# Attention 1 with V and O joined, normalisations moved to ScalarE, and a mixture routed in three groups

**Profiler page.** The page is one execution under the profiler, slowest core; times in us unless marked ns, Lnnn a source line. Parts: engine busy times, 40 slices in busy tenths (PEclk is TensorE's granted clock), DMA queues, the critical chain, the costliest instruction groups (busy, mean ns, idle before and its releaser), DMA issues.

```text
span 893.5 us, 16831 instructions
## 1 busy us (share of the span) xinstructions
PE 697.2 (78%) x4743; PEld 643.1 (72%) x4744; DVE 498.7 (56%) x1397; ACT 408.7 (46%) x948; POOL 361.1 (40%) x438
## 2 busy tenths in 40 slices
PE   5988786792466778663557689989899999979995
PEld 4777665682466767562446578989899999979995
DVE  2777886610344556442688874445257655664653
ACT  2434332230343544432243344546476766754762
POOL 1333536773233545433133360066125433452333
PEclk9999996696788999988678898989999999989998
DMA  7500001285332545345223102135255262563432
GB/s 210 176 13 24 12 12 38 94 304 189 96 120 90 161 123 155 115 138 197 64 82 95 60 30 84 48 135 187 87 136 138 47 148 38 147 178 94 99 52 23
DMA packets 66429, 94.72 MB, mean 106 GB/s; under 512 B 6885, under 2 KB 56793, under 8 KB 66137
## 3 DMA queue, kind: packets, MB, share of 16 engines
q1 hardware_dynamic: 46905, 49.32, 18.4%
q0 software_dynamic: 17312, 42.87, 17.2%
q10 hardware_dynamic: 2176, 2.10, 0.7%
HBM read 60.73 MB, written 33.54 MB: 106 GB/s over the span
## 4 chain that ended last, share of the span: by engine, by line
PE 43%; DVE 13%; DMA 10%; POOL 7%; issue 7%; ACT 3%; SPq 2%; DVEq 1%; POOLq 0%; ACTq 0%
PE YY L923 17%; PE bank L913 14%; DMA XG<-xr 6%; POOL xr L542 5%; PE YY L857 4%; PE bank L676 3%; PE bank L849 2%; DVE X L1702 2%; DMA yt<-Y,IDX 1%; POOL rstd L508 1%; DVE st L1334 1%; DMA W1S<-in_L_ffn_ew 1%; SPq L314 1%; DMA G<-yt 1%; ACT hF L1169 1%
## 5 line engine op out<-in xcount | busy, mean ns | idle before, releaser
L498 POOL TENSOR_TENSOR rest<-mhalf 128x1 f32<-128x1 f32 x127 | 50.2, 396 | 248.2 <-DVE Y L1787 121.2
L1216 ACT ACTIVATE hH<-bank,BCOL 128x256 fp32r<-128x256 f32 x216 | 109.2, 505 | 82.4 <-PE bank L913 60.6
L1720 DVE TENSOR_TENSOR hL<-hF,hH 128x256 fp32r<-128x256 f32 x216 | 89.5, 429 | 67.2 <-ACT hF L1216 65.5
L1216 ACT ACTIVATE hF<-bank,BCOL 128x256 f32<-128x256 f32 x216 | 110.3, 511 | 0.0
L542 POOL DMA_INDIRECT xr<-XNR,POSI x80 | 80.8, 1010 | 31.7 <-issue 23.4
L508 POOL TENSOR_TENSOR rstd<-ve,mhalf 128x2 f32<-128x2 f32 x48 | 34.6, 725 | 138.4 <-DVE ve L1345 83.0
L913 PE MATMUL bank<-xgH,even_w1h 128*128 128x256 f32 x288 | 81.9, 292 | 7.9 <-ACT hF L1216 7.6
L676 PE MATMUL bank<-ident,XG 128*128 128x128 f32 x212 | 36.8, 301 | 64.9 <-DMA XG<-xr 64.9
L913 PE MATMUL bank<-xgH,even_w1l 128*128 128x256 f32 x288 | 80.6, 288 | 0.0
L923 PE MATMUL YY<-even_w2h,hH 128*128 128x256 f32 x288 | 77.7, 294 | 0.0
L676 PEld LDWEIGHTS bank<-ident,XG 128*128 128x128 f32 x212 | 25.9, 152 | 70.0 <-DMA XG<-xr 70.0
(11 more groups left out here) (256 smaller groups left out, 1991.6 us busy)
## 6 DMA issues: line engine op xcount, KB each, us to landing
XG<-xr SPq DMA_DIRECT2D x53, 272.0 KB, 2.9
W1S<-in_L_ffn_ew POOLq DMA_DIRECT2D x8, 1024.0 KB, 9.2
W2S<-in_L_ffn_ew POOLq DMA_DIRECT2D x8, 1024.0 KB, 6.6
xr<-PAD SPq DMA_DIRECT2D x23, 272.0 KB, 4.4
G<-yt SPq DMA_DIRECT2D x24, 256.0 KB, 3.7
CTXS<-in_ctx SPq DMA_DIRECT2D x16, 256.0 KB, 2.7
W1S<-in_L_ffn_eW SPq DMA_DIRECT2D x15, 256.0 KB, 3.0
W2S<-in_L_ffn_eW SPq DMA_DIRECT2D x15, 256.0 KB, 3.4
```

Of the source, the lines that this page charges most:

```text
L498: return pool.tensor_tensor(rest[:, cell:cell + 1], mhalf[:, 0:1], mhalf[:, 0:1], ALU.add)
L1216: return act.activation(dst, pH[hc % m.hidden][:, 0:BLK], ACT.Relu, bias=cols(L + "sb1", q * m.HC + hc))
L1720: dve.tensor_tensor(hL[:, hc, :], hF[:, hc % m.hidden, :], hH[:, hc, :].bitcast(F32), ALU.subtract).then_inc(f["hL"], 1)
```

**Timings so far.**

| what | value |
|---|---|
| median of 3 runs | 896.8 us |
| the profiled execution's own time | 895.41 us |
| its span in the profile | 893.5 us |
| TensorE busy | 697.2 us (78%) |
| VectorE busy | 498.7 us (56%) |
| ScalarE busy | 408.7 us (46%) |
| GpSimd busy | 361.1 us (40%) |

**Reference program.**

```python
x = x + tanh(g_xattn[0]) * attention1(layernorm(x), ctx, mask)
x = x + tanh(g_ffn[0])   * mixture1(layernorm(x))    # 15 experts, 3 of them for each row
x = x + tanh(g_xattn[1]) * attention2(layernorm(x), ctx)
x = x + tanh(g_ffn[1])   * mixture2(layernorm(x))    # 8 experts, 2 of them for each row

# attention1
q, k, v = Q @ Wq + bq, K @ Wk + bk, V @ Wv + bv
w = softmax(where(mask == 0, -1e9, q @ k.T / 16))
out = layernorm((w @ v) @ Wo + bo) * g0 + beta0
# attention2: softmax(q @ k.T / 4) @ ctx, with q = rows and k = v = ctx, no weights
# mixture1
shared = relu(x @ sW1 + sb1) @ sW2 + sb2             # hidden 256
p, i = top_k(softmax(x @ router_W + router_b), 3)
routed = sum over the 3 of p * (relu(x @ eW1[i] + eb1[i]) @ eW2[i] + eb2[i])
# mixture2: hidden 1024, root mean square norm of x first, sigmoid router,
# top 2 with normalised weights, else the same
```

**Modification.** Attention 1: `WM` = Wv Wo is computed once, and bv Wo is added to bo, so that weights times `ctx WM` is already the output. V's bias, the `aT` copy and the second projection go. The mask is one table of plus and minus limits, used with a minimum on the raw scores. ScalarE normalises as x * rstd + shift, and GpSimd makes rstd and shift in three small steps. Scores and masking run a batch ahead. VectorE adds the residual, beta and the bias of the shared expert, which GpSimd added before. Attention 2: ScalarE also normalises and squares, and the next batch's scores and maxima come before the output. Mixture 1: three groups of 6, 6 and 4 tiles, the first routed and sent during batches 4 to 6 of attention 1; three pads before the first block, then one for each expert; the expert weights are loaded by ScalarE's queue. Mixture 2: x is added by VectorE rather than by matmuls with the identity.

```diff
-HALVES = 2
-HT = T // HALVES
+GROUPS = (((0, 6), (6, 12), (12, 16)), ((0, 8), (8, 16)))
+AHEAD = 3
...
@@ sync: mixture 1
-                with sp.Fori(0, M0.E) as e:
-                    n = table(sp, NCNT, e, 0, B * S)
-                    sp.dma_start(tiles(xr0[bass.ds(e * REGION + n, BLK), :]), PAD[:]).then_inc(r0["pad"], 16)
-                sp.wait_ge(r0["pad"], 16 * (M0.E + 1))
-                sp.wait_ge(f0["sent0"], 16 * M0.K * HT)
-                sp.wait_ge(f0["sent1"], 16 * M0.K * HT)
+                def pad(q):
+                    n = table(sp, NCNT, q - 1, 0, B * S)
+                    sp.wait_ge(r0["pad"], 16 * q)
+                    sp.dma_start(tiles(xr0[bass.ds((q - 1) * REGION + n, BLK), :]), PAD[:]).then_inc(r0["pad"], 16)
+                for q in range(1, AHEAD + 1):
+                    pad(q)
+                sp.wait_ge(r0["pad"], 16 * (AHEAD + 1))
+                sp.wait_ge(f0["sent"], 16 * M0.K * T)
...
-                    if not isinstance(q, int) or q + 2 <= M0.E:
-                        sp.wait_ge(r0["w2l"], q)
-                        load_expert0(sp, q + 2, par)
+                    if not isinstance(q, int):
+                        pad(q + AHEAD)
+                    elif q == M0.E - AHEAD + 1:
+                        sp.wait_ge(r0["pad"], 16 * (M0.E + 1))
@@ gpsimd
+            def power_shift(k, s, b, par):
+                shf = shift[k // 2][:, par, :]
+                pool.wait_ge(s["ve"], b + 1)
+                pool.tensor_tensor(rstd[k][:, par, :], ve[k][:, par, :], mhalf[:], ALU.pow).then_inc(s["rstd"], 1)
...
+                pool.tensor_tensor(shf, mv[k][:, par, :, 0], rstd[k][:, par, :], ALU.mult).then_inc(s["rstd"], 1)
+                pool.wait_ge(s["rstd"], 3 * b + 2)
+                pool.tensor_tensor(shf, shf, minus[:], ALU.mult).then_inc(s["rstd"], 1)
...
+            def att0(b, par):
+                if has(b, -1):
+                    power_shift(2, f0, b - 1, 1 - par)
+                if b == 5:
+                    send(M0, f0, 0, 0, 1)
+                if b == 6:
+                    send(M0, f0, 0, 3, 4)
+                if has(b, 2):
+                    power_shift(0, s0, b + 2, par)
+                if b == 5:
+                    send(M0, f0, 0, 1, 3)
+                if b == 6:
+                    send(M0, f0, 0, 4, 6)
+                power(1, s0["ve2"], s0["rstd2"], b, par)
@@ tensor: attention 1
                 pe.wait_ge(s0["ex"], NI * (b + 1))
                 turn(pE, EX, s0["e"])
                 if has(b, 1):
+                    scores0(b + 1)
                     v0(b + 1)
...
-                project_T(pO, VV, EXT, s0["av"])
-                if has(b, -2):
-                    mix_turn(f0, b - 2, par)
+                project(pO, EXT, VV, s0["av"])
                 if has(b, 2):
                     x0(b + 2, par)
-                pe.wait_ge(s0["aT"], b + 1)
-                project(pO, aT, WA[3], s0["o"])
-                if has(b, -2):
-                    mix_logits(M0, f0, b - 2, par)
-                if has(b, 1):
-                    scores0(b + 1)
-                if isinstance(b, int) and b == B - 2:
-                    ranks(M0, f0, 0)
+                if has(b, -1):
+                    mix_turn(f0, b - 1)
+                    mix_logits(M0, f0, b - 1)
...
+            turn(pM, WA[2], s0["fold"])
...
+            project(pO, WVT, WA[3], s0["fold"])
+            for c in range(C):
+                mm = pe.matmul(pE[:, 0, :], BVB[:, c, :], WA[3][:, c, :], start=(c == 0), stop=(c == C - 1))
@@ tensor: mixture 2, shared expert
-                    pe.wait_ge(f["bias"], b + 1)
-                    for i in range(NI):
-                        pe.matmul(pY[i][:, 0:D], ident[:], xtile(b, i), start=True, stop=False)
                     for hc in range(m.HC):
-                        output_parts(b, 0, hc, False)
+                        output_parts(b, 0, hc, hc == 0)
@@ scalar: attention 1, then the experts of mixture 1, then attention 2
+            def normalise(k, s, b, par, dst, width, ready, done):
+                act.wait_ge(s["rstd"], 3 * (b + 1))
...
+                for i in range(NI):
+                    act.activation(dst[:, i, 0:D], xtile(b, i), ACT.Identity, bias=shift[k // 2][:, par, i:i + 1],
+                                   scale=rstd[k][:, par, i:i + 1]).then_inc(done, 1)
...
-                act.wait_ge(s0["av"], b + 1)
-                act.copy(aT[:], pO).then_inc(s0["aT"], 1)
-                if has(b, -2):
-                    mix_turned(f0, b - 2, par)
+                if has(b, -1):
+                    mix_normalise(f0, b - 1, 1 - par, f0["xn"])
+                if has(b, 2):
+                    x_normalise(s0, b + 2, par)
+                if has(b, 1):
+                    values(b + 1)
...
+                    if not isinstance(q, int) or q + 2 <= m.E:
+                        act.wait_ge(r0["w2l"], q)
+                        load_expert0(act, q + 2, par)
                     with act.Fori(lo, hi) as r:
                         chunks(r, q)
...
+            def rms(b, par):
+                mix_normalise(f1, b, par, f1["xh"])
+                square(b, par)
@@ vector: attention 1
-                dve.tensor_tensor(SC[:], pS, each(MM[:, par, :], NI), ALU.mult).then_inc(s0["sc"], 1)
-                dve.wait_ge(s0["sc"], 2 * b + 1)
-                dve.tensor_tensor(SC[:], SC[:], each(MB[:, par, :], NI), ALU.add).then_inc(s0["sc"], 1)
+                dve.tensor_tensor(SC[:], pS, each(MB[:, b * S:(b + 1) * S], NI), ALU.min).then_inc(s0["sc"], 1)
...
+            def att0(b, par):
+                if has(b, -1):
+                    finish(b - 1, 1 - par)
+                    mix_stats(M0, f0, b - 1, 1 - par)
+                if b == 4:
+                    start0(0)
+                if b == B - 1:
+                    start0(1)
                 if has(b, 2):
                     dve.wait_ge(x_in[1], 16)
                     x_stats(s0, b + 2, par)
+                if b == 4:
+                    choose0(0)
+                if b == 5:
+                    rows0(0)
                 if has(b, -2):
+                    add_bias(f0, b - 2, "L0_ffn_sb2")
+                add_beta(b)
+                dve.wait_ge(s0["ex"], NI * (b + 1))
+                dve.reciprocal(rs[:], sums[:]).then_inc(s0["rs"], 1)
                 if has(b, 1):
+                    masked(b + 1)
                 out_stats(b, par)
+                out_centre(b, par)
+                if has(b, -1):
+                    mix_logits(M0, f0, b - 1)
@@ vector: mixture 2, shared expert
+                    xb = wide(xbatch(X, b), NI)
+                    dve.tensor_tensor(xb, xb, each(ROW["L1_ffn_sb2"][:, :], NI), ALU.add).then_inc(f["bias"], 1)
...
+                    dve.wait_ge(f["y"], b + 1)
+                    for i in range(NI):
+                        dve.tensor_tensor(Y[:, i, :], xtile(b, i), pY[i][:, 0:D], ALU.add).then_inc(f["yread"], 1)
@@ vector: attention 2
-                if has(b, -1):
-                    mix_normalise(M1, f1, b - 1, 1 - par)
-                    mix_square(f1, b - 1, 1 - par)
-                if has(b, 2):
-                    x_normalise(s1, b + 2, par)
+                if has(b, 1):
+                    maxima1(b + 1)
+                if has(b, -1):
+                    mix_mean_square(f1, b - 1, 1 - par)
```

More of the change, by code:

```diff
@@ L179, in program @@
         rstd = [sb(f"rstd{k}", [P, 2, NI]) for k in range(4)]
+        shift = [sb(f"shift{k}", [P, 2, NI]) for k in range(2)]
+        minus = sb("minus", [P, NI])
         junk = sb("junk", [P, 2, NI, D])
@@ L260, in program @@
         pX = two[6]
-        pR, pN = bank[4][:, 0:HT * CE], bank[4][:, HT * CE:HT * CE + CE]
+        pR, pN, pL = pL[:, 0:T * CE], pL[:, T * CE:T * CE + CE], pL[:, 512 - NI * CE:512]
         def stage(prefix, names):
             return {n: sem(f"{prefix}_{n}") for n in names.split()}
[L268 to L272, removed]
+        LN = "ln ve rstd xn t "
+        s0 = stage("att0", LN + "xT ctx0 ctx1 mask fold c ctxT q qT k kT v V s sc nmx ex e eT av rs tt ln2 ve2 rstd2 z beta x")
+        s1 = stage("att1", LN + "xT ctx0 ctx1 c ctxT s nmx ex e eT av rs x")
+        MIX = LN + ("xa bias l lg w2s h hT y rt er chosen ranked sent pos tables ws w0 w1 "
                     "xg xt xgT xgL ")
@@ L275, in program @@
         r0 = stage("ex0", "pad w1h w1l w2h w2l h hT hL y yd meta carried moved0 moved1 g0 g1 sum")
-        f1 = stage("mix1", MIX + "yread hL pad room cw bw stored moved0 moved1 carried ve2 rstd2 xh")
+        f1 = stage("mix1", MIX + "yread hL pad room cw bw stored moved0 moved1 carried sq ve2 rstd2 xh")
         x_in = [sem("x_in0"), sem("x_in1")]
@@ L508, in power, with send @@
                 pool.tensor_tensor(rstd[k][:, par, :], ve[k][:, par, :], mhalf[:], ALU.pow).then_inc(done, 1)
[L510 to L515, removed]
-            pool.wait_ge(consts, N_CONSTS)
[L519 to L532, removed]
```

(155 more changed lines are left out.)

348 lines of the change are left out of this document (132 added, 216 removed).

**Effect.** Run time went down by 5.4%.

The changed kernel took 847.91 us (median of 4 runs, 842.89 to 851.52) against 896.41 us before (4 runs). The ratio is 0.9462 with a 95% interval of 0.9395 to 0.9528. The profiled execution took 850.84 us with a span of 849.2 us.

A forecast was written before the change was run, and what follows sets the result against it. Attention 1 was taken as paced by TensorE and VectorE, the tail by serial sends, attention 2 by VectorE. Terms 15 + 24 + 5 + 13 + 5 = 62 us, 59 kept, gave 838 us, range 816 to 862.

The forecast's parts named there:

- a stage that was forecast as unchanged: Experts of mixture 1: pads leave the front but share SyncE's queue and memory with block loads; counted as no change.
- Attention 1, forecast 15 us shorter: Attention 1: joining V and O drops 64 matmuls, VectorE hands work to ScalarE; 15 us off after 3 us for the fold.
- The tail, forecast 29 us shorter: Tail before mixture 1: 18 of 48 serial sends move into attention 1, 24 us; sends not waiting behind GpSimd's residual, 5 us.
- Attention 2, forecast 13 us shorter: Attention 2, VectorE-bound: ScalarE normalising and squaring, and no wait for powers, bring a batch from 11.5 to 9.5 us; 13 us.
- The rival named in the prediction: Both attentions latency bound at old pace through GpSimd, ScalarE, VectorE; pads delay 15 experts' fetches 2 us each; about 903 us; slower 0.03.
- Mixture 2, forecast 5 us shorter: Mixture 2: identity matmuls, 0.86 us a batch, go for 7 us; 5 kept since VectorE waits for each output before routing.

**Why the forecast time was right and its parts were not.**

The forecast was 838 us with a range of 816 to 862; 847.91 us was measured. 48.5 us came of the 59 that were forecast. That the time fell in the range is luck: one large term that the forecast left out stood against two large ones that it counted and that did not come.

**The main cause, and the step that was missing.** Of the 44.3 us by which the span got shorter, 27.9 us come from the experts of mixture 1, a stage that was forecast as unchanged. The cause is the move of the expert weights' loads from SyncE's queue to ScalarE's. With that move alone made in the kernel before, it took 870.6 us instead of 896.8; with that move alone taken back in the changed kernel, it took 881.9 us instead of 847.9. On SyncE's queue the loads wait until VectorE has made the low part of W2, and the fetch of the next expert's rows stood behind that wait, two issues and the reads of its table entries; 3.2 us passed from the end of the low part to the fetch, while TensorE was idle. With the loads elsewhere TensorE's idle time that ends with a fetched block falls from 64.9 to 32.2 us, and to 31.0 us with the move alone. Not all of the 27.9 us is waiting: TensorE's granted clock in the stage rose from 0.88 to 0.96, and its matmuls were busy 8.3 us less. The clock rose with the move alone as well (0.94) and fell to 0.88 when it was taken back. The prediction read the queue as something that pads and fetches would now share, and priced only what was added to it, not the wait that left it. The chain of waits before the change shows the wait, as a weight load of SyncE between the low part and the fetch.

The Trainium skill, page "DMA: Bandwidth & Descriptors", section "Anatomy of one DMA — SWDGE (gpsimd) path", says that a semaphore wait happens on the issuing sequencer before the DMA is dispatched, not in the DMA engines. The trace agrees: the fetch lands in 2.9 us before and 2.8 after (medians), and only its start moved. The same page, section "Rules for kernel authors", says that spreading DMAs over several engines does not help bandwidth and saves only issue time. No run here tests the bandwidth. The saving was larger here, 26 to 34 us of the kernel's time: what went is a wait that stood in front of the fetch of each next expert, and not only the two issues of 0.4 us.

**Attention 1, forecast 15 us shorter: the size came, by other parts.** The last sum into X moved from 159.07 to 144.73 us, 14.3 us. With all row sends of mixture 1 put behind attention 1, it ended at 133.7 us. So the joined projection, the normalisations and the early scores gave 25.4 us, and the 18 sends inside took 11 of them, where the forecast kept 3 us for that. Some of both figures is clock: without the sends TensorE's granted clock in the stage was 0.96 instead of 0.92. And the unchanged code of attention 1 ended at 159.07 us in one trace and at 156.07 in another.

**The tail, forecast 29 us shorter (24 from 18 sends fewer, 5 from an earlier start): the step failed.** It got 0.6 us shorter. The forecast had no pads ahead of the first block, and three stayed there. It took the sends as one chain from which every send taken out shortens the end. They are two chains: the sends inside attention 1 delay its powers, and with them the last batches, and the second group can't be sent before VectorE has routed it. VectorE does that behind the last batch, by its order of work: the second group holds rows of batches 3 to 5 only. GpSimd sent nothing from 132.65 to 158.38 us. What routing the second group earlier would give was not tried. With all 48 sends behind attention 1 the first fetch came at 203.1 us instead of 200.2: the early sends are worth 2.9 us there. With all 15 pads in front of the first block it came 6.0 us later, and the kernel took 4.4 us more, a difference within the spread of its runs.

**Attention 2, forecast 13 us shorter: the step failed.** It got 0.9 us longer, though VectorE was busy 11.9 us less. (The term's own working does not come out either: 2 us a batch over 8 batches are 16 us.) The rival named in the prediction, that the chain through GpSimd, ScalarE and VectorE is bound by latency, is what happened here, and not in attention 1. ScalarE copied the mixture's turned rows behind its new normalisation, TensorE stood in front of the router's matmuls, and VectorE waited for the logits. With only these two pieces of ScalarE's work swapped, the stage fell from 106.2 to 98.5 us and the kernel from 847.9 to 840.7 us. In four traces with the changed kernel's order the stage took 104.5 to 107.7 us.

**Mixture 2, forecast 5 us shorter: the time of its shared expert stayed at 122 us, and most of the term was there under it.** The identity matmuls are gone (0.86 us a batch). In the profiled executions TensorE's granted clock in this stage was 0.94 before and 0.90 after. In two other traces of the same changed code the clock was 0.94, and the stage took 118.2 and 118.3 us, 3.9 us less than before; in two more it took 119.8 us at 0.93 and 123.0 us at 0.89. A cost that the forecast did not have stands against it. From the last sum of attention 2 to the point from which TensorE runs through, 8.0 us pass (482.20 to 490.20) where 2.9 did (524.14 to 527.03): ScalarE first normalises and squares the last batch, and only then empties the first PSUM banks of the shared expert. That this handover takes 5.1 us is read from the two traces; it was not tried apart. The experts of mixture 2, which were not touched, came out 2.2 us shorter; that was left open.

**What to carry to other kernels.**

SyncE's queue took its waits and issues in order here, and that order was worth 26 to 34 us. Before pricing what a change adds to a queue, ask what waits it takes out, and whether anything that another engine stands idle for is issued behind them. Work taken out of a serial tail is worth its length only if what remains can start earlier; look for when the remaining work becomes ready, and whether its inputs or only the order of another engine's work make it late. When a bound engine hands work to an idle one, place the new work behind whatever other engines wait for, or the time comes back as a chain of latencies.

**What the hardware showed that was not expected.**

A wide operation of GpSimd held one of VectorE's until it ended. In attention 2 of the changed kernel GpSimd subtracts the low part of a weight (128x2048), and VectorE's pair of scalings started beside it takes 5.13 us, where the same pair takes 0.87 us a batch later. GpSimd's timeline, then VectorE's:

```profile
415.25 4.53 POOL L629 TENSOR_TENSOR even_w1l<-W1S,even_w1h 128x2048 fp32r<-128x2048 f32 x1
```

```profile
415.33 5.13 DVE L1376 SCALAR_TENSOR_TENSOR XNR<-XNR,rstd,row_L_ffn_norm_weight 128x256 f32<-128x256 f32 x2
...
430.60 0.87 DVE L1376 SCALAR_TENSOR_TENSOR XNR<-XNR,rstd,row_L_ffn_norm_weight 128x256 f32<-128x256 f32 x2
```

The Trainium skill, page "SBUF — State Buffer", section "SBUF: two separate sides", says that VectorE and GpSimd share a pair of ports as an exclusive lock, held for a whole instruction, and that a VectorE operation takes part when it is in a 2-port mode or, against a GpSimd operation that reads SBUF, when it has two SBUF inputs. The 5.13 us beside 4.53 us agree with that: the scaling reads XNR and a row of weights, and four more traces of the changed kernel's code have the same 5.12 to 5.13 us. In the kernel before, GpSimd's subtraction at 514.19 (4.52 us) had VectorE's sum X<-bank,rsg,X beside it at 515.17, which reads one wide input from PSUM, and the pair of sums took its usual 0.88 us. In attention 2 the changed kernel lost 4.3 us of VectorE's time at 415 and 2.9 at 472, the kernel before 3.1 at 459. What moving these subtractions would give was not tried.
